# A hybrid layer kernel on 8 cores: where in stage 2 row 1's cross parts and row 0's second expert run stand

**Profiler page.** The page is one execution under the profiler, slowest core; times in us unless marked ns, Lnnn a source line. Parts: engine busy times, 40 slices in busy tenths (PEclk is TensorE's granted clock), DMA queues, the critical chain, the costliest instruction groups (busy, mean ns, idle before and its releaser), DMA issues. The chain is left out here.

```text
span 711.5 us, 11652 instructions; the slowest of 8 cores (701.1 to 711.5 us)
## 1 busy us (share of the span) xinstructions
PE 618.3 (87%) x4579; PEld 389.3 (55%) x4593; DVE 461.2 (65%) x906; ACT 232.6 (33%) x463; POOL 229.6 (32%) x202
## 2 busy tenths in 40 slices
PE   5799868889899999977899979875788999979996
PEld 2486334655455665554565556653465666645564
DVE  3644887877788887766379963579753554773333
ACT  1232614243433323335432325510222223323332
POOL 1013586814614210028542325520001312322322
PEclk9955988896999999999999999995599999999999
DMA  8700004000011002020332120110212111003210
GB/s 213 231 0 0 1 1 133 2 1 0 1 62 31 30 31 75 16 89 9 92 101 56 45 60 5 22 37 0 59 16 86 37 36 49 23 29 112 69 60 29
DMA packets 35784, 34.71 MB, mean 49 GB/s; under 512 B 19601, under 2 KB 25810, under 8 KB 35218
## 3 DMA queue, kind: packets, MB, share of 16 engines
q1 hardware_dynamic: 35730, 33.98, 16.6%
HBM read 30.69 MB, written 3.28 MB: 48 GB/s over the span
## 5 line engine op out<-in xcount | busy, mean ns | idle before, releaser
L483 POOL TENSOR_TENSOR fb_hp<-fb_h,fb_hp 128x512 f16<-128x512 f32 x54 | 65.0, 1203 | 162.5 <-ACT fb_hp L472 162.5
L400 PE MATMUL bank<-WD,fb_hp 128*128 128x256 f16 x648 | 81.0, 273 | 7.5 <-POOL fb_hp L483 7.1
L570 DVE TENSOR_TENSOR fb_th<-fb_th,fb_spread 128x512 f32<-128x512 f32 x48 | 35.9, 749 | 70.8 <-ACT fb_th L464 56.1
L400 PEld LDWEIGHTS bank<-WD,fb_hp 128*128 128x128 f16 x648 | 61.8, 98 | 29.4 <-POOL fb_hp L483 13.5
L472 ACT CAST fb_hp<-fb_h 128x512 f16<-128x512 f32 x54 | 33.4, 618 | 94.5 <-DVE fb_h L579 94.3
L363 PE MATMUL bank<-fb_xt,WU 128*128 128x512 f16 x216 | 56.7, 396 | 2.2 <-DVE fb_h L579 2.2
L363 PE MATMUL bank<-fb_xt,WG 128*128 128x512 f16 x216 | 56.0, 394 | 0.5 <-DVE fb_xt L500 0.5
L464 ACT ACTIVATE fb_th<-bank,FS 128x512 f32<-128x512 f32 x54 | 37.1, 687 | 52.0 <-PE bank L363 51.8
L281 POOL TENSOR_TENSOR ve<-ve,consts 128x1 f32<-128x1 f32 (+1 forms) x20 | 16.4, 819 | 102.7 <-DVE ve L276 102.7
L579 DVE SCALAR_TENSOR_TENSOR fb_h<-bank,FU,fb_th 128x512 f32<-128x512 f32 x54 | 40.5, 750 | 11.7 <-PE bank L363 8.4
L363 PEld LDWEIGHTS bank<-fb_xt,WU 128*128 128x128 f16 x216 | 21.1, 102 | 28.2 <-issue 4.2
(11 more groups left out here) (321 smaller groups left out, 1317.9 us busy)
## 6 DMA issues: line engine op xcount, KB each, us to landing
fb_spread<-fb_weights SPq DMA_DIRECT2D x48, 256.0 KB, 3.3
up<-fa_weights SPq DMA_DIRECT2D x12, 256.0 KB, 3.2
gate_down<-in_gate SPq DMA_DIRECT2D x1, 2304.0 KB, 13.1
up<-in_up SPq DMA_DIRECT2D x1, 2304.0 KB, 20.0
gate_down<-in_down SPq DMA_DIRECT2D x1, 2304.0 KB, 11.5
X<-in_x SPq DMA_DIRECT2D x2, 512.0 KB, 13.9
WR<-in_w_rkvo SPq DMA_DIRECT2D x1, 1024.0 KB, 7.1
gate_down<-fa_weights SPq DMA_DIRECT2D x4, 256.0 KB, 3.3
```

Of the source, the lines that this page charges most:

```text
L400: last = pe.matmul((YA, YB)[t // 2][:, (t % 2) * C:(t % 2) * C + C], self.hp[:, e % 2, ph, t * P:t * P + P], WD[:, pw, e, :], start=e == 0 ...
L483: eng.tensor_tensor(self.hp[:, e % 2, 1, :], self.h[:, :], self.hp[:, e % 2, 0, :], ALU.subtract)\
L570: dve.tensor_tensor(th, th, self.spread[r % SLOTS], ALU.mult).then_inc(self.s["wd"], 1)
```

**Starting point.**

| what | value |
|---|---|
| time, median of 3 runs | 716.77 us (715.99 to 729.68) |
| the profiled execution | 713.31 us, span 711.5 us (core 6, the slowest) |
| mean granted TensorE clock of core 6 | 0.914 |
| busy in the span | TensorE 618.3 us (87%), VectorE 461.2 (65%), ScalarE 232.6 (33%), GpSimd 229.6 (32%) |
| row 1's cross parts on VectorE | from 488.43 to 508.97 us |
| the last nine of the 16 cross steps, their durations summed | 8.7 us |
| turn of run 1 on TensorE | begins at 500.21 us |
| a pair of pieces at full clock, start to start | 1.3 us |

**Computes.**

```python
# delta rule: 8 heads of 32, token by token
def step(S, inp):
    qt, kt, vt, bt = inp
    Sk = jnp.einsum('bhk,bhkv->bhv', kt, S)
    S = S + jnp.einsum('bh,bhk,bhv->bhkv', bt, kt, vt - Sk)
    ot = jnp.einsum('bhk,bhkv->bhv', qt, S)
    return (S, ot)
...
# expert layer: 16 experts, 4 of them chosen per token from 2 of 4 groups, and 2 shared ones
tidx, tw = _route(x, router_weight, e_bias)
g = jnp.einsum('th,eih->tei', x, gate_w)
u = jnp.einsum('th,eih->tei', x, up_w)
h = jax.nn.silu(g) * u
yo = jnp.einsum('tei,ehi->teh', h, down_w)
combine = jnp.zeros((T, E), tw.dtype).at[jnp.arange(T)[:, None], tidx].add(tw)
routed = jnp.einsum('te,teh->th', combine, yo)
```

**Patch.** Only the order list of stage 2 changes. Row 0's run 1 is turned after cross part 1 of row 1 instead of after part 7's first step; its weights (weigh.1, parts.1) are made ahead of apply.1; cross parts 3 to 7 stand between pieces of run 1; apply.1 stands behind piece 40 instead of piece 11, and the chain of row 1 has 37 pieces from key_state.1.0 to update.1.15. Run 2 is turned at piece 84 instead of 87. Up to invert.1.15.1 the words are the same in the same order but for line breaks. The cut diff:

```diff
--- before.py
+++ after.py
@@ -52,42 +52,41 @@
 SCHEDULE_2 = """
...
-    query.0.13 update.0.13 invert.1.14.0 key_state.0.14 query.0.14 finish.0.2.3 invert.1.14.1 invert.1.15.0
-    invert.1.15.1 update.0.14 cross.1.0.0 finish.0.2.4 key_state.0.15 query.0.15 cross.1.0.1 cross.1.1.0
-    update.0.15 finish.0.3.0 cross.1.1.1 cross.1.2.0 finish.0.3.1 cross.1.2.1 cross.1.3.0 cross.1.3.1
-    finish.0.3.2 cross.1.4.0 finish.0.3.3 finish.0.3.4 cross.1.4.1 cross.1.5.0 cross.1.5.1 cross.1.6.0
-    cross.1.6.1 cross.1.7.0 ffn_turn.1 route.1 cross.1.7.1 rank_groups.1 +10 rank_experts.1 +1 apply.1.0
-    apply.1.1 key_state.1.0 weigh.1 query.1.0 parts.1 update.1.0 +2 key_state.1.1 +1 query.1.1 update.1.1 +5
-    key_state.1.2 query.1.2 update.1.2 +2 key_state.1.3 query.1.3 +2 update.1.3 key_state.1.4 query.1.4
-    update.1.4 +4 key_state.1.5 query.1.5 update.1.5 finish.1.0.0 finish.1.0.1 +2 finish.1.0.2 +1 finish.1.0.3
-    +1 key_state.1.6 +3 query.1.6 +1 update.1.6 +1 key_state.1.7 +2 query.1.7 finish.1.0.4 +1 update.1.7 +1
-    finish.1.1.0 +2 key_state.1.8 query.1.8 update.1.8 finish.1.1.1 +1 key_state.1.9 query.1.9 update.1.9 +2
-    key_state.1.10 +2 query.1.10 update.1.10 +1 key_state.1.11 +2 finish.1.1.2 finish.1.1.3 query.1.11
-    update.1.11 +1 finish.1.1.4 +3 key_state.1.12 +1 finish.1.2.0 +1 finish.1.2.1 query.1.12 update.1.12 +5
-    key_state.1.13 query.1.13 update.1.13 +1 finish.1.2.2 finish.1.2.3 +1 key_state.1.14 +5 query.1.14 +2
-    finish.1.2.4 update.1.14 +2 key_state.1.15 +1 query.1.15 update.1.15 finish.1.3.0 +1 finish.1.3.1
-    finish.1.3.2 +6 finish.1.3.3 finish.1.3.4 +7 ffn_turn.2 +3 route.2 +3 rank_groups.2 +12 rank_experts.2 +3
-    ffn_out.1 +5 weigh.2 +2 parts.2 +101 ffn_out.2
...
+    finish.0.2.3 invert.1.14.1 invert.1.15.0 invert.1.15.1 update.0.14 finish.0.2.4 key_state.0.15 query.0.15
+    update.0.15 cross.1.0.0 finish.0.3.0 cross.1.0.1 finish.0.3.1 finish.0.3.2 finish.0.3.3 cross.1.1.0 finish.0.3.4
+    cross.1.1.1 ffn_turn.1 cross.1.2.0 route.1 cross.1.2.1 rank_groups.1 +10 rank_experts.1 +1 weigh.1 parts.1
+    cross.1.3.0 +2 cross.1.3.1 +2 cross.1.4.0 +2 cross.1.4.1 +2 cross.1.5.0 +2 cross.1.5.1 +2 cross.1.6.0 +2
+    cross.1.6.1 +3 cross.1.7.0 +3 cross.1.7.1 +9 apply.1.0 apply.1.1 key_state.1.0 +1 query.1.0 update.1.0 +1
+    key_state.1.1 +1 query.1.1 +1 update.1.1 +1 key_state.1.2 +1 query.1.2 update.1.2 +1 key_state.1.3 +1 query.1.3
+    update.1.3 +1 key_state.1.4 +1 query.1.4 +1 update.1.4 +1 key_state.1.5 +1 query.1.5 update.1.5 +1 finish.1.0.0
+    finish.1.0.1 key_state.1.6 +1 query.1.6 update.1.6 +1 finish.1.0.2 finish.1.0.3 key_state.1.7 +1 query.1.7 +1
+    update.1.7 +1 finish.1.0.4 key_state.1.8 +1 query.1.8 update.1.8 +1 key_state.1.9 +1 query.1.9 update.1.9 +1
+    finish.1.1.0 finish.1.1.1 key_state.1.10 +1 query.1.10 +1 update.1.10 +1 finish.1.1.2 finish.1.1.3
+    key_state.1.11 +1 query.1.11 update.1.11 +1 finish.1.1.4 key_state.1.12 +1 query.1.12 update.1.12 +1
+    key_state.1.13 +1 query.1.13 +1 update.1.13 +1 finish.1.2.0 finish.1.2.1 key_state.1.14 +1 query.1.14
+    update.1.14 +1 finish.1.2.2 finish.1.2.3 key_state.1.15 +1 query.1.15 update.1.15 +1 finish.1.2.4 finish.1.3.0
+    finish.1.3.1 +2 finish.1.3.2 finish.1.3.3 +3 finish.1.3.4 +2 ffn_turn.2 +3 route.2 +3 rank_groups.2 +13
+    rank_experts.2 +3 ffn_out.1 +5 weigh.2 +2 parts.2 +101 ffn_out.2
 """
```

More of the change, by code:

```diff
@@ L54 @@
 SCHEDULE_2 = """
[L55 to L74, removed]
@@ L90 @@
-    ffn_out.1 +5 weigh.2 +2 parts.2 +101 ffn_out.2
+    norm_x2.0 ffn_turn.0 route.0*3 rank_groups.0 project_in.0 +2 project.0.0 project.0.1*2 +2 turn.0.0*3 project.0.2
+    pairs.0.0 turn.0.1 rank_experts.0 +1 project.0.3*1 +1 pairs.0.1 turn.0.2 +5 weigh.0 +1 parts.0 pairs.0.2
+    turn.0.3 +2 pairs.0.3 +12 invert.0.1.0 +2 invert.0.1.1 invert.0.2.0 invert.0.2.1 +1 invert.0.3.0 invert.0.3.1
+    invert.0.4.0 +4 invert.0.4.1 +2 invert.0.5.0 +2 invert.0.5.1 +2 invert.0.6.0 invert.0.6.1 invert.0.7.0 +2
@@ new lines @@
+    invert.0.7.1 invert.0.8.0 invert.0.8.1 +3 invert.0.9.0 invert.0.9.1 +1 invert.0.10.0 invert.0.10.1 invert.0.11.0
+    invert.0.11.1 +7 invert.0.12.0 invert.0.12.1 invert.0.13.0 invert.0.13.1 +5 invert.0.14.0 +1 invert.0.14.1 +5
+    invert.0.15.0 invert.0.15.1 cross.0.0.0 +1 cross.0.0.1 +6 cross.0.1.0 cross.0.1.1 +4 cross.0.2.0 cross.0.2.1
+    cross.0.3.0 +1 cross.0.3.1 +4 cross.0.4.0 +1 cross.0.4.1 +1 cross.0.5.0 +1 cross.0.5.1 +1 cross.0.6.0 +5
+    cross.0.6.1 +5 cross.0.7.0 cross.0.7.1 +15 ffn_out.0 norm_x2.1 apply.0.0 apply.0.1 project_in.1 key_state.0.0
@@ new lines @@
+    project.1.0 query.0.0 update.0.0 project.1.1 key_state.0.1 query.0.1 update.0.1 turn.1.0 project.1.2
+    key_state.0.2 query.0.2 pairs.1.0 turn.1.1 update.0.2 project.1.3 pairs.1.1 key_state.0.3 query.0.3 turn.1.2
+    update.0.3 key_state.0.4 query.0.4 update.0.4 finish.0.0.0 pairs.1.2 finish.0.0.1 key_state.0.5 turn.1.3
+    query.0.5 update.0.5 key_state.0.6 finish.0.0.2 finish.0.0.3 finish.0.0.4 query.0.6 pairs.1.3*2 update.0.6
+    key_state.0.7 query.0.7 update.0.7 key_state.0.8 finish.0.1.0 query.0.8 update.0.8 finish.0.1.1 finish.0.1.2
@@ new lines @@
+    key_state.0.9 query.0.9 update.0.9 key_state.0.10 query.0.10 invert.1.1.0 invert.1.1.1 invert.1.2.0 finish.0.1.3
+    invert.1.2.1 invert.1.3.0 invert.1.3.1 invert.1.4.0 update.0.10 invert.1.4.1 invert.1.5.0 invert.1.5.1
+    invert.1.6.0 key_state.0.11 query.0.11 invert.1.6.1 invert.1.7.0 invert.1.7.1 finish.0.1.4 invert.1.8.0
+    invert.1.8.1 invert.1.9.0 invert.1.9.1 invert.1.10.0 update.0.11 invert.1.10.1 invert.1.11.0 invert.1.11.1
+    invert.1.12.0 finish.0.2.0 invert.1.12.1 key_state.0.12 query.0.12 update.0.12 key_state.0.13 invert.1.13.0
@@ new lines @@
+    finish.0.2.1 invert.1.13.1 finish.0.2.2 query.0.13 update.0.13 invert.1.14.0 key_state.0.14 query.0.14
+    finish.0.2.3 invert.1.14.1 invert.1.15.0 invert.1.15.1 update.0.14 finish.0.2.4 key_state.0.15 query.0.15
+    update.0.15 cross.1.0.0 finish.0.3.0 cross.1.0.1 finish.0.3.1 finish.0.3.2 finish.0.3.3 cross.1.1.0 finish.0.3.4
+    cross.1.1.1 ffn_turn.1 cross.1.2.0 route.1 cross.1.2.1 rank_groups.1 +10 rank_experts.1 +1 weigh.1 parts.1
+    cross.1.3.0 +2 cross.1.3.1 +2 cross.1.4.0 +2 cross.1.4.1 +2 cross.1.5.0 +2 cross.1.5.1 +2 cross.1.6.0 +2
```

**After the run.** New time over old: 1.043, so slower.

The changed kernel takes 750.95 us (median of 4 runs, 742.09 to 753.39); the kernel before took 717.38 us beside it. The ratio is 1.043, with a 95% interval of 1.032 to 1.055. The forecast was 726 us, 716 to 736. Ratios here are taken over undisturbed runs alone, so they need not equal the quotient of two medians.

The account below looks back on a forecast made before the run. TensorE was taken as the limit except from 491 to 508 us, where VectorE's cross steps were. 13 us lost to apply, about 4 given back, 1 to 2 opened: net about 10 us slower, 726 us, range 716 to 736.

Parts of the forecast that it names:

- the tail: Stretch behind the chain, to the end of the second run: the prediction named no cost or gain there.
- the earlier start: Second run's first gate: predicted at 503 us instead of 507.99, 5 us earlier, counted as gained.
- From the first gate to apply: Second run, 503 to 550 us: apply 32 us later with 29 more pieces (18.9 us), so 13 us lost.
- The 9.2 us from the store of the inverse to apply: Read from the kernel before (509.00 to 518.23) and used to put apply at 550 us.
- The credit behind apply: After 518 us: idle time and low clock that vanish give back about 4 us.
- the shorter chain: Row 1's chain: 42 pieces instead of 69 up to its last norm to fill waits; 1 to 2 us may open.
- another stretch at half clock: Place not given: a further stretch of low clock could add some time to the net 10 us; no size given.

Follow-up runs that it names:

- the late apply alone: Kernel before with only the list from rank_groups.1 on changed (weights first, apply at piece 40), without its cross steps: 740.11 us, ratio 1.026.

**Why the prediction was wrong.**

The main cause of the loss is the new order of weights, pieces and apply in the second expert run, and of ranks and pieces at its end: TensorE is left waiting where the old order gave it work. With only that part of the change made (weights first, apply at piece 40, the short chain, the tail), the stretch from row 0's last query to the end took 232.5 us against 213.5 before and 239.1 after: 19.0 of the 25.6 us that the median core lost. TensorE's idle time in the stretch grew from 21.3 to 35.3 us, and low clock under work costs an estimated 6 us more than before. The direction was forecast rightly, the size was not (10 us forecast, 33.6 measured, 717.38 to 750.95 us). Three terms failed: the earlier start was counted as a gain, a credit was given behind apply that did not come, and the end of the run was put at nothing.

**The earlier start.** The forecast said that the second run's first gate comes 5 us earlier and that this is a gain. It came 2.8 us earlier (15.8 instead of 18.6 us after row 0's last query). With the early turn alone the whole stretch grew by 4.7 us (218.2 against 213.5). The failed step is that TensorE's idle time there was taken as free to fill. VectorE was the limit of that stretch; the early turn made it stand for 2.4 us before operands from ScalarE, and everything behind it, the inverse first, came later (stored 23.8 instead of 19.6 us after the last query). In the changed kernel the early turn and the cross steps between pieces together stand for the 6.6 us between 232.5 and 239.1.

**From the first gate to apply.** This step held. The forecast had TensorE still until the weights, the spread weights 7 us later, the cross steps held behind them and apply 47 us after the first gate (503 to 550 us). Measured: 46.0 us, with waits of 6.1 us for the weights and, from core to core, of 2.6 to 6.1 us for the inverse. One term in it was lucky. The 9.2 us from the store of the inverse to apply were read where TensorE did not wait for the inverse, so they were not the time of the transfer; with a wait they came out at 7.9 to 10.9 us. At 0.65 us each, the 29 more pieces are 18.9 of the 35.8 us added, which leaves 17.0 us lost. Two experiments put bounds on parts of it. With only the weights moved ahead of apply the whole stretch grew by 7.1 us. With the changed kernel's cross steps moved ahead of the wait for the spread weights and nine pieces from before apply to behind the chain, the inverse was stored 25.5 instead of 37.2 us after the first gate, but the end came only 3.4 us sooner.

**The credit behind apply.** The forecast gave back 4 us for idle time and low clock that vanish, and charged 1 to 2 us for the shorter chain. The net of this was 2 to 3 us gained. Measured, apply to the last state update took 64.8 instead of 78.5 us, 13.7 less, with 25 pieces fewer (34 instead of 59), which are 16.3 us: 2.6 us lost. The failed term is the credit, missed by some 5 us. Part of it is clock: apply itself starts after a new wait and at half clock. With TensorE's waits filled with matmuls on zeros, apply to the last update was 62.8 us, 2.0 less (1.7 less when both kernels ran again). With the late apply alone, where no wait stands in front of apply, it was 62.4 us, which is 0.2 us lost by the same count. So the shorter chain itself cost next to nothing, where 1 to 2 us were charged.

**The tail.** The forecast did not look behind the chain. Pieces and ranks were reordered there too: the ranking of the third run moved from after piece 105 to after piece 103, and so onto VectorE between the last expert's weighting and its h. The last down pieces then waited 6.6 us instead of 1.9. With two pieces put back in front of it, the wait was 1.8 us and the stretch 5.3 us shorter. This is the largest term that the forecast lacked, and it left it out without a reason. From the last state update to the third run's first gate the time rose by 5.8 us with 4 pieces fewer (2.6 us), 8.4 us lost in all. A new wait of 1.9 us in it is that of the third run's turn for its norm, which the old order covered with pieces.

The sum, by these differences: -2.8 + 17.0 + 2.6 + 8.4 + 0.5 (the third run) = 25.7 us, against 25.6 measured. The forecast had -5 + 18 - 4 + 1 or 2. The warned-of "another stretch at half clock" is in the parts named: behind the waits for the weights, for the inverse and at the tail, three stretches of 3 to 7 us at 0.50, an estimated 1 to 3 us each.

**The rest, about 8 us.** The time rose by 33.6 us, the median core's stretch by 25.6; the lowest times on both sides, 715.99 and 742.09 us, lie 26.1 apart. In the profiled execution of 751.5 us cores 0 and 1 had a granted clock of 0.81 from about 527 to 686 us, broken by two stretches of 0.50, and took 257.0 and 254.1 us for the stretch, where the other six took 237 to 241; the slowest of those six had a span of 740.4 us. In another profiled execution of the same kernel, without such a stretch, the time was 741.32 us. The metric is that of the slowest core, so one slowed pair can set it. The low clock is shown, as is its price of some 10 us in this execution. What brings it on is not: with the waits filled the kernel took 738.34 us on one chip and 747.44 us on another, where the unfilled one took 750.05, and the low clock also came in stage 1, in front of all that the change touches. The kernel before meets low clocks too: of its 33 executions with clocks on record, 22 had a pair of neighbouring cores (0 and 1, 2 and 3, and so on) with a mean granted clock below 0.90, against 7 of 8 of the changed kernel. Whether the new order makes it more frequent or dearer stays open.

What was not isolated by a kernel of its own is the split of the 19.0 us beyond 7.1 us for the weights and some 5.3 us for the tail. The 6.6 us left, by difference, are those of apply at piece 40 and of the new places of pieces and norms; the parts of that kernel's trace put 3.2 us of them between first gate and apply (10.3 less 7.1) and most of the rest, about 3 us, behind the last state update (8.4 less 5.3).

**What to carry to other kernels.**

An idle engine is not free time as long as another engine sets the pace of the stretch: ask first what the filler puts in front of the pacing engine. With in-order engines, check for every moved entry what stands directly ahead of it on each engine; two pieces in the wrong place cost 5 us here, as much as the earlier start was meant to earn. When a list is reordered, walk all of it, the tail too. To find a loss, cut the time at the same instructions in both kernels and take the pieces' own time out of each part.

**What the runs showed of the hardware.**

A third level of TensorE's clock appeared, between half and full. A pair of pieces (six matmuls) took 1.75 us at 0.81, against 1.46 us at full clock, and pairs followed each other at 1.57 instead of 1.30 us, as on core 0 of the changed kernel:

```profile
540.48 1.75 PE L362 MATMUL bank<-fb_xt,WG 128*128 128x512 f16 x6
542.05 1.75 PE L362 MATMUL bank<-fb_xt,WU 128*128 128x512 f16 x6
```

It held for some 90 to 160 us, but for stretches of 0.50 in between, and, in the cases seen, struck cores in pairs: 0 and 1 in the changed kernel, 0 and 1 with the cross steps first, and in stage 1 cores 6 and 7 in the kernel with the late apply alone and cores 0, 1, 4 and 5 in the second run with filled waits. The Trainium skill, page TensorE: Matmul & The Clock Gate, section Seeing it yourself, tells of a peak-current limiter that takes a whole die to 13/16 of the clock (0.8125) once three of its cores run dense matmuls. The level agrees with the 0.81 here; that a whole die falls does not, as cores 2 and 3, of the same die, showed no 0.81 and 1.00 in most of the chain while cores 0 and 1 had 0.81.

After the wait of 6.1 us for the weights TensorE took up work at a granted clock of 0.50 on all eight cores of the changed kernel (on core 0 from 516 to 522 us), and after the wait for the inverse apply's groups took 1.93 instead of 1.06 us. The Trainium skill, same page, section HAM oscillation — how this bites in real kernels, says that a wait for data can throttle the array so that the next work starts cold; the trace agrees. What filling the waits gave back in the whole stretch is small: 1.7 us of 239.1 the first time, nothing the second time (238.4 us in both kernels).
